# A sparse graph attention kernel: later handovers from VectorE, one search round, and quads at the end

**Profiler page.** One profiled execution on the slowest core, in us unless ns is written; L12 is line 12 of the kernel. 1 busy time (PEld: TensorE's weight loads), 2 busy tenths in 40 slices (PEclk: granted clock), 3 DMA queues, 4 the chain that ended last, 5 costly groups with the idle time before them and its releaser, 6 DMA issues.

```text
span 1216.4 us, 13325 instructions
## 1 busy us (share of the span) xinstructions
PE 787.3 (65%) x3678; PEld 545.2 (45%) x3678; DVE 734.9 (60%) x2084; ACT 554.8 (46%) x421; POOL 528.6 (43%) x495
## 2 busy tenths in 40 slices
PE   3656659486738567756956946856208666887584
PEld 2422237254525345423732722634007556676484
DVE  7443464656675765763754665674427678777854
ACT  5667776465567485787768768511000000000100
POOL 9017644244242504015023033431377777575770
PEclk9985568788769788776876977878658779888787
DMA  9999999698979898999989989800530011111110
GB/s 326 278 287 400 401 408 403 264 353 322 353 268 342 332 402 335 415 410 396 421 332 406 394 336 409 326 7 14 184 122 15 15 27 26 20 22 19 22 20 9
DMA packets 89394, 299.33 MB, mean 246 GB/s; under 512 B 47926, under 2 KB 50110, under 8 KB 57060
## 3 DMA queue, kind: packets, MB, share of 16 engines
q1 hardware_dynamic: 74532, 289.65, 62.9%
q0 software_dynamic: 14144, 8.74, 3.8%
q10 hardware_dynamic: 640, 0.07, 0.0%
HBM read 298.12 MB, written 6.51 MB: 250 GB/s over the span
## 4 chain that ended last, share of the span: by engine, by line
PE 33%; DVE 22%; DMA 14%; issue 10%; ACT 9%; POOL 5%; DVEq 5%; POOLq 1%; SPq 1%; ACTq 0%
PE psS L791 22%; DMA arena<-in_adj 13%; ACT arena L553 8%; PE psC L735 8%; DVE arena L1084 5%; POOL G L491 5%; DVE at_code L956 2%; DVE code L954 2%; DVE work L958 1%; PE psA L762 1%; PE psW L755 1%; DVE room L1107 1%; DVE arena L1159 1%; DVE arena L1157 1%; DVEq L955 1%
## 5 line engine op out<-in xcount | busy, mean ns | idle before, releaser
L491 POOL DMA_INDIRECT G<-table,idx x442 | 481.0, 1088 | 495.4 <-DVE idx L992 288.4
L553 ACT ACTIVATE arena<-arena,minus_half 128x2048 bf16<-128x2048 int32 x252 | 492.6, 1994 | 72.1 <-DMA arena<-in_adj 71.5
L735 PE MATMUL psC<-arena,planes 128*128 128x342 bf16 x1512 | 332.9, 375 | 198.4 <-ACT arena L553 196.3
L791 PE MATMUL psS<-arena,ident 128*128 128x256 f32 (+1 forms) x1468 | 360.5, 410 | 49.9 <-DVE arena L1084 49.9
L791 PEld LDWEIGHTS psS<-arena,ident 128*128 128x128 f32 x1468 | 305.5, 212 | 102.0 <-issue 55.1
L735 PEld LDWEIGHTS psC<-arena,planes 128*128 128x128 bf16 x1512 | 157.5, 113 | 358.3 <-ACT arena L553 206.2
L1084 DVE TENSOR_TENSOR arena<-G,e 128x704 f32<-128x704 f32 (+5 forms) x276 | 215.0, 848 | 79.6 <-PE psS L791 62.7
L954 DVE MAX8 code<-psC 128x8 f32<-128x342 f32 x63 | 32.8, 520 | 226.8 <-PE psC L735 226.8
L571 ACT ACTIVATE e<-e 128x176 f32<-128x176 f32 (+11 forms) x23 | 6.9, 299 | 245.8 <-DVE e L1069 245.8
L781 PE MATMUL psA<-ident,length 128*1 128x128 f32 x46 | 13.1, 384 | 144.2 <-DVE idx L992 97.9
L519 POOL TENSOR_TENSOR rstd<-var,power 128x4 f32<-128x4 f32 (+1 forms) x13 | 16.0, 1234 | 162.9 <-DVE var L1133 141.7
(11 more groups left out here) (153 smaller groups left out, 614.5 us busy)
## 6 DMA issues: line engine op xcount, KB each, us to landing
arena<-in_adj SPq DMA_DIRECT2D x252, 1024.0 KB, 11.9
G<-table,idx POOLq DMA_INDIRECT x442, 4.2
acc<-in_adj SPq DMA_DIRECT2D x8, 512.0 KB, 4.1
acc<-scores SPq DMA_DIRECT2D x8, 512.0 KB, 5.3
arena<-in_adj SPq DMA_DIRECT2D x8, 512.0 KB, 11.1
arena<-scores SPq DMA_DIRECT2D x8, 512.0 KB, 11.8
table<-wh SPq DMA_DIRECT2D x4, 528.0 KB
table<-wh SPq DMA_DIRECT2D x16, 132.0 KB
```

The costliest lines, as they stand in the source:

```text
L491: pool.indirect_dma_start(out=G[b][:, k * ROW:(k + 1) * ROW], out_offset=None, in_=tabs[JOBS[j].layer], in_offset=bass.IndirectOffsetOnAxi ...
L553: act.activation(signs[n % SIGNS][:, 0:PART], ring[n % RING].bitcast(I32), ACT.Sign, bias=minus_half[:, :])\
L735: done = pe.matmul(psC[c][:, 0:WIDTH], planes[part * PER_PART + k], signs[n % SIGNS][:, k * WIDTH:(k + 1) * WIDTH], start=(part == 0 and k ...
L791: done = pe.matmul(psS[h][:, 0:n * F], ident[:, :], prod[nth % 2][:, (k - lo) * n * F:(k - lo + 1) * n * F], start=(k == 0), stop=(k == jo ...
```

**Timings so far.**

| what | value |
|---|---|
| median of 3 runs | 1216.23 us (1216.12 to 1216.24) |
| profiled execution, its own time | 1218.19 us |
| its span | 1216.4 us |
| mean granted TensorE clock | 0.789 |
| busy: PE, DVE, ACT, POOL | 787.3, 734.9, 554.8, 528.6 us |
| HBM | 298.12 MB read, 6.51 MB written |
| load of one part, issue to landing | 11.9 us, x252 |
| chain that ended last: PE, DVE, DMA, issue, ACT | 33, 22, 14, 10, 9% |

**Computes.**

```python
h = jnp.maximum(_layernorm(x, axis=-1), 0.0)
x = x + gat(h, adj, W0, a0)      # W0 used transposed
h = jnp.maximum(_layernorm(x, axis=-1), 0.0)
x = x + gat(h, adj, W1, a1)

def gat(h, adj, W, a):
    Wh = h @ W
    e = leaky_relu((Wh @ a[:64])[:, None] + (Wh @ a[64:])[None, :], 0.2)
    attention = softmax(where(adj > 0, e, -9e15), axis=1)
    return elu(attention @ Wh)
```

**Change tried.**

- A unit has a new number `lag` (3, or 2 from tile 24 on): it is weighed `lag` tiles after it is scored, where it was in the same tile, and TensorE adds up its chunks one or two tiles later, in parts 1 and 3. ScalarE's exponential of the scores comes at the tile in which it is weighed.
- A tail has a new step `finished`, two or three tiles after `scaled`, at which ScalarE takes the ELU's exponential and VectorE goes on; before, these were in the tile after `scaled`. `grown` comes from a table, and `turned` is one or two tiles after it (unit 0's as before).
- A piece of the dense tile is scored by VectorE three tiles ahead of ScalarE's exponential, not two; its load is issued a tile earlier, and the pieces are 3 or 4 tiles apart instead of 3.
- One search round in place of two from tile 24 on, and two in place of three for tiles 1 to 3.
- Tiles 48 to 55 are two quads, not one unit of 8, and the chunks may hold 13 slots of a quad, not 12.
- The list of a unit is made later within VectorE's tile, and its length is read off a tile later.
- The second layer's jobs cover the same tiles with the same slots, in another order.

```diff
--- before.py
+++ after.py
@@ -35,8 +35,8 @@
 SIGNS = 6
 SLOTS = 30
 MOST = 8
-PICKS = 128
-CHUNK = 12 * 4 * F
+PICKS = 64
+CHUNK = 13 * 4 * F
 G4 = 4
 QUADS = TILES // G4
 BUFFERS = 3
@@ -50,6 +50,7 @@
     slots: int
     rounds: int
     scored: int
+    lag: int
 
     @property
     def last(self):
@@ -58,6 +59,14 @@
     @property
     def picks(self):
         return 8 * self.rounds
+
+    @property
+    def weighed(self):
+        return self.scored + self.lag
+
+    def summed(self, at, every):
+        half, part = divmod(at, every // 2) if self.n > G4 else (0, at)
+        return self.weighed + self.lag - 1 + half, 1 + 2 * part
 
 
 @dataclass(frozen=True)
@@ -77,44 +86,44 @@
     unit: int
     half: int
     scaled: int
+    finished: int
     grown: int
     turned: int
 
 
 
 
-UNITS = (Unit(1, 3, 30, 3, 11), Unit(4, 4, 26, 2, 14), Unit(8, 4, 22, 2, 17), Unit(12, 4, 24, 2, 20),
-         Unit(16, 4, 20, 2, 23), Unit(20, 4, 20, 2, 27), Unit(24, 4, 18, 2, 31), Unit(28, 4, 16, 2, 35),
-         Unit(32, 8, 24, 2, 43), Unit(40, 8, 22, 2, 51), Unit(48, 8, 22, 2, 59), Unit(56, 4, 16, 2, 63),
-         Unit(60, 4, 16, 2, 70))
+UNITS = (Unit(1, 3, 30, 2, 11, 3), Unit(4, 4, 26, 2, 15, 3), Unit(8, 4, 22, 2, 18, 3), Unit(12, 4, 24, 2, 21, 3),
+         Unit(16, 4, 20, 2, 25, 3), Unit(20, 4, 20, 2, 29, 3), Unit(24, 4, 18, 1, 32, 2), Unit(28, 4, 16, 1, 36, 2),
+         Unit(32, 8, 24, 1, 44, 2), Unit(40, 8, 22, 1, 52, 2), Unit(48, 4, 18, 1, 55, 2), Unit(52, 4, 16, 1, 59, 2),
+         Unit(56, 4, 16, 1, 63, 2), Unit(60, 4, 16, 1, 67, 2))
 KEPT = [sum(u.slots for u in UNITS[:k]) for k in range(len(UNITS) + 1)]
 STEPS = 80
 
 
 PIECES = 8
 PIECE = N // PIECES
-DENSE_AT = [8 + 3 * k for k in range(PIECES)]
-JOINED = DENSE_AT[-1] + 5
-
-
+DENSE_AT = (10, 14, 18, 22, 26, 30, 33, 37)
+JOINED = DENSE_AT[-1] + 6
+
+
+GROWN = {1: 27, 2: 30, 3: 33, 4: 37, 5: 40, 6: 42, 7: 45, 0: 50, 8: 53, 9: 61, 10: 63, 11: 67, 12: 70, 13: 74}
 TAILS = []
-for u in (1, 2, 3, 4, 5, 6, 0, 7, 8, 9, 10, 11, 12):
+for u, grown in GROWN.items():
     unit = UNITS[u]
     if u == 0:
-        TAILS.append(Tail(0, 0, 0, JOINED + 2, JOINED + 4, JOINED + 5))
-    elif unit.n == G4:
-        at = unit.scored + 3
-        TAILS.append(Tail(unit.first // G4, u, 0, at, at + 2, at + 3))
+        TAILS.append(Tail(0, 0, 0, JOINED + 3, JOINED + 5, grown, grown + 1))
     else:
-        at = unit.scored + 4
-        TAILS += [Tail(unit.first // G4 + h, u, h, at, at + 4, at + 5 + h) for h in range(2)]
-POWERS = (1, 2, 3, 4, 5, 6, 0, 7, 8, 9, 10, 11, 12)
-POW_AFTER = {3: (1,), 4: (2,), 5: (3, 4), 6: (5,), 7: (6, 0, 7), 9: (8,), 10: (9,), 12: (10, 11, 12)}
-
-ALWAYS_0 = (16, 14, 12, 12, 10, 10, 10, 8, 12, 12, 12, 6, 6)
+        at = unit.weighed + unit.lag - 2 + unit.n // G4
+        TAILS += [Tail(unit.first // G4 + h, u, h, at, at + unit.lag + h, grown + h, grown + h + unit.lag - 1)
+                  for h in range(unit.n // G4)]
+POWERS = tuple(GROWN)
+POW_AFTER = {4: (1,), 5: (2,), 6: (3,), 7: (4, 5, 6), 8: (7, 0), 9: (8,), 11: (9,), 12: (10,), 13: (11, 12, 13)}
+
+ALWAYS_0 = (16, 14, 12, 12, 10, 10, 10, 8, 12, 12, 6, 6, 6, 6)
 JOBS = [Job(0, u.first, u.n, u.slots, ALWAYS_0[k], k, (KEPT[k], KEPT[k + 1])) for k, u in enumerate(UNITS)]
-LAYER_1 = ((4, 6, 30, 16), (8, 9, 24, 12), (6, 8, 26, 14), (9, 10, 22, 12), (10, 11, 22, 12), (11, 13, 20, 10),
-           (1, 2, 26, 14), (2, 3, 22, 12), (0, 1, 30, 16), (3, 4, 24, 12))
+LAYER_1 = ((8, 9, 24, 12), (4, 6, 30, 16), (6, 8, 26, 14), (9, 10, 22, 12), (10, 12, 22, 12), (12, 14, 20, 10),
+           (2, 3, 22, 12), (1, 2, 26, 14), (0, 1, 30, 16), (3, 4, 24, 12))
 for lo, hi, slots, always in LAYER_1:
     JOBS.append(Job(1, UNITS[lo].first, UNITS[hi - 1].last + 1 - UNITS[lo].first, slots, always, -1, (KEPT[lo], KEPT[hi])))
 ONES = len(UNITS)
@@ -197,8 +206,8 @@
         over_n = sb("over_n", [P, 1])
         code = sb("code", [P, PICKS])
         at_code = sb("at_code", [P, PICKS], U32)
-        bases = {2: sb("bases_2", [P, 16 * MOST]), 3: sb("bases_3", [P, 24 * 3])}
-        work = sb("work", [P, 9 * PICKS])
+        bases = {1: sb("bases_1", [P, 8 * MOST]), 2: sb("bases_2", [P, 16 * G4])}
+        work = sb("work", [P, max(9 * PICKS, 2 * WIDTH)])
         masks, top_bit, valid = (work[:, k * 2 * PICKS:(k + 1) * 2 * PICKS] for k in range(3))
         bit_at = work[:, 6 * PICKS:8 * PICKS].bitcast(I32)
         place_of = work[:, 8 * PICKS:9 * PICKS]
@@ -427,13 +436,13 @@
                 if behind == TABLED + 1:
                     store_mean(0)
                 for k in range(PIECES):
-                    if (t, part) == (DENSE_AT[k] - 1, 3):
+                    if (t, part) == (DENSE_AT[k] - 2, 3):
                         load_dense_0(k)
                 for n, tail in enumerate(TAILS):
-                    if (t, part) == (tail.turned + 1, 3):
+                    if (t, part) == (tail.turned + 2, 3):
                         store_rows(n)
             for n, tail in enumerate(TAILS):
-                if (tail.turned + 1) * PARTS + 3 - PARTS >= STREAM - RING:
+                if (tail.turned + 2) * PARTS + 3 - PARTS >= STREAM - RING:
                     store_rows(n)
             store_mean(1)
 
@@ -601,24 +610,24 @@
 
             def after_part(t, part):
                 if part == 0:
+                    for u, unit in enumerate(UNITS):
+                        if unit.weighed == t:
+                            exp(u)
+                    for i, tail in enumerate(TAILS):
+                        if tail.finished == t:
+                            elu_exp(i, G4)
                     if t - 3 in DENSE_AT:
                         dense_exp(DENSE_AT.index(t - 3))
+                    if t == JOINED + 2:
+                        dense_scales(0)
+                if part == 1:
+                    for i, tail in enumerate(TAILS):
+                        if tail.turned == t - 1:
+                            copy_turned(QUADS + i)
                 if part == 2:
                     for i, tail in enumerate(TAILS):
-                        if tail.turned == t - 1:
+                        if tail.turned == t - 2:
                             copy_rows(QUADS + i, tail.quad * G4)
-                    for i, tail in enumerate(TAILS):
-                        if tail.scaled == t - 1:
-                            elu_exp(i, G4)
-                if part == 3:
-                    for u, unit in enumerate(UNITS):
-                        if unit.scored == t - 1:
-                            exp(u)
-                    for i, tail in enumerate(TAILS):
-                        if tail.turned == t:
-                            copy_turned(QUADS + i)
-                    if t == JOINED + 1:
-                        dense_scales(0)
 
             act.wait_ge(set_up, 1)
             square(0)
@@ -826,30 +835,23 @@
                 taken["flags"] = 1
                 pe.matmul(turned, over_all[:, :], ident[:, :], start=True, stop=True).then_inc(over_turned, 1)
 
-            def chunk_at(u, at):
-
-                unit, every = UNITS[u], len(chunks_of(u))
-                if unit.n > G4:
-                    return [(2, 0), (2, 2), (3, 1), (3, 3)][at * 4 // every]
-                return [(2, 2), (3, 1), (3, 1)][at]
-
             def after_part(t, part):
+                if part == 0 and t - 5 in DENSE_AT:
+                    dense_products(DENSE_AT.index(t - 5))
                 for u, unit in enumerate(UNITS):
                     for at in range(len(chunks_of(u))):
-                        if (t - unit.scored, part) == chunk_at(u, at):
+                        if (t, part) == unit.summed(at, len(chunks_of(u))):
                             sum_chunk(u, at)
-                if part == 0:
+                if part == 1:
+                    for i, tail in enumerate(TAILS):
+                        if tail.turned == t:
+                            turn_features(QUADS + i)
+                if part == 2:
+                    if t - 3 in DENSE_AT:
+                        turn_dense(DENSE_AT.index(t - 3))
                     for i, tail in enumerate(TAILS):
                         if tail.turned == t - 1:
                             multiply(QUADS + i, 1)
-                if part == 2:
-                    if t - 3 in DENSE_AT:
-                        turn_dense(DENSE_AT.index(t - 3))
-                    if t - 4 in DENSE_AT:
-                        dense_products(DENSE_AT.index(t - 4))
-                    for i, tail in enumerate(TAILS):
-                        if tail.turned == t:
-                            turn_features(QUADS + i)
                 if part == 3:
                     for u, unit in enumerate(UNITS):
                         if unit.last == t - 1:
@@ -911,7 +913,7 @@
                 dve.memset(mean_key[:, t:t + 1], float(t * KEYS + MEAN_ROW + 1))
             for t in range(TILES + 1):
                 dve.memset(limits[:, t:t + 1], float(t * KEYS))
-            for rounds, n in ((2, MOST), (3, 3)):
```

(26 more changed lines are left out.)

**Effect.** The edit saved 5.9% of the run time.

The changed kernel took 1144.59 us (1143.95 to 1145.44, 4 runs) against 1216.24 us measured beside it: ratio 0.9408, 95% interval 0.9391 to 0.9425, or 71.6 us less. The two profiled executions have spans of 1216.4 and 1142.8 us, 73.6 us apart (that of the kernel before was 2 us over its median), and they split at two moments: the end of ScalarE's last sign (the stream is in) and GpSimd's first gather of the second layer.

A forecast was written before the change was run, and what follows sets the result against it. The prediction took the 16 DMA engines as the floor under the adjacency stream; from 1216 us it subtracted 41 us for the stream and 2 us for what follows, giving 1173 us, 8 times in 10 between 1151 and 1201 us.

The forecast's parts named there:

- The DMA engines are the floor of the stream: First 790 us: the 16 DMA engines bound the adjacency stream; filling their share to 1.03 yields at most 64 us.
- Two thirds of that come back, 41 us: In the adjacency stream: of the 64 us DMA shortfall, two thirds, about 41 us, were expected back.
- Behind the stream and in the second layer, 2 us together: After the stream: last quad scored three steps sooner, second layer's first gather shorter; together given 2 us.
- Tails piling up behind the stream, the way to a slower kernel: Behind the stream: quads' tails pile up; stream gains only 10 us, end grows 20 us: 1226 us; slower, chance 0.07.
- ScalarE's handovers in program order empty the DMA engines: From 200 to 790 us: ScalarE's 151 us of stops empty the DMA engines; later handovers give about one tile more.
- The three search passes are off the path by themselves: On VectorE: dropping three passes for 40 tiles saves about 62 us busy time, off the path, but makes VectorE less late.

**Why the prediction was right in direction and short in size.**

The forecast was 1173 us (1151 to 1201); measured were 1144.6 us, below the range. The forecast gain was 43 us, the measured one 71.6.

- *The DMA engines are the floor of the stream, and 64 us is the most that can be had there, by filling the DMA share to 1.03.* Borne out. The stream gave back 56.9 us, and 61.3 us with the scores weighed in their own tile; between 200 and 400 us the DMA share went from 0.85 to 1.02. The Trainium skill (Perfetto Trace Analysis, Roofline) bounds a core that is active alone by its 16 DMA engines, at about 435 GB/s; the trace stays below it: from 200 us on the full stretches moved 409 to 411 GB/s, gathers beside them, and from 60 to 200 us, at a share of 1.03, 374 to 375.
- *Two thirds of that come back, 41 us.* This step failed by its size: the term was 56.9 us, 16 us more. The share was a guess that no row carried (and two thirds of 64 us are 43, not 41).
- *Behind the stream and in the second layer, 2 us together.* This step failed too, and missed most for its size: it was 10.0 + 6.8 = 16.8 us. With tiles 48 to 55 put back as one unit and the second layer's old job order, those two stages took 17.2 and 6.9 us longer and the stream the same. The diff showed both changes; the shorter first gather (24 slots in place of 30) was named and given almost nothing. Tails piling up behind the stream, the way to a slower kernel, show only there: the stretch behind the stream took 82.1 us against 74.9 before the change, with the unit also scored one step later.
- *ScalarE's handovers in program order empty the DMA engines, and about one more tile for each frees them.* Half right. The stops were there (54.1, 50.4 and 46.7 us from 200 to 790 us) and the parts signed go with them, but they stand in for each other, and most of them also end without the extra tile. With the dense schedule alone the dense stop of 50.4 us vanished and the transpose's grew from 34.5 to 49.0 us (200 to 500 us). Taking the dense schedule or the late features out of the changed kernel cost nothing measurable (ratios 0.9412 and 0.9399 against 0.9408); taking the late weighing out gained (0.9316). The Trainium skill (PSUM — Partial Sum Buffer, Engine vs sequencer instructions) has the queues of ScalarE and VectorE as strict FIFO, and the trace agrees: behind an exponential that had waited 16.5 us, six signs ran in a row in 11.5 us, their loads landed.
- *The three search passes are off the path by themselves, but make VectorE less late.* The first half is wrong. With the shorter search alone the kernel before took 1188.8 against 1218.9 us beside it; without it the changed kernel took 1169.0 us, ratio 0.9592 against 0.9408. From 600 us on the loads ran at 399 GB/s with it alone, 372 before.

The main cause of the measured gain is that ScalarE, whose signs free the buffers of the stream, no longer stands waiting for VectorE, or for TensorE behind it. From 200 to 500 us it stood 112.5 us for anything but a load before the change and 0 after it, and 166 of the stream's 252 parts of 1 MB instead of 147 were signed by 500 us. The SyncE queue, which issues the loads, stood 58.7 us for VectorE in the same stretch, on the small loads of the dense pieces, and 0 after. At the 2.76 us that the changed kernel took for each part from there on (86 parts in 237.3 us) these 19 parts are 52 us, most of the stream's 56.9; the kernel before took 2.80 us for each, so the second half hardly changed. Eleven kernels ran, these two and nine with pieces of the change put in or taken out, and these waits sort them: 112.5, 101.8, 83.8 and 55.5 us go with 147, 151, 156 and 158 parts, and 31.6 us or less with 164 to 166.

Once the units' work is spread over VectorE's tiles, most of these waits are gone without the extra tile of a handover. Before, one tile held the scores of one unit, the ELU of another, the list of a third, a dense piece and the weighing: 24.7 us without a stop in tile 27, against about 10 us for the loads of a tile and a ring of 6 parts, a tile and a half. After, the time between searches in tiles 12 to 31 was at most 16.2 us. With the old feature handover put back in the changed kernel the wait for the transpose was 1.0 us (34.5 before the change), with the old dense schedule that for the dense maximum 9.6 us (50.4), and with the old dense and ELU handovers together 17.9 and 10.1 us (50.4 and 25.2). In the kernel before, the new dense schedule and feature handover together left 55.5 us of waits and 158 parts. The length of the longest tile alone doesn't measure this: with those two it was 26.2 us, more than before, and the changed kernel has one of 21.0 us later in the stream. What all seven kernels at 164 to 166 parts share, and the other four lack, is that the units are scored at new tiles, their features are grown later (those of tiles 4 to 7 in tile 27, not 19), their lists are made later within a tile and their chunks may hold 13 slots. No kernel had one of these alone, so which of them brings the gain stays open.

In the second half of the stream, with the units of 8, the shorter search is worth 16.8 us and the ELU's room (taken out together with the dense handover) 21.9 us: so much later did the last sign come without them. The pace there hardly changed even so; 4.4 us of the stream are what the late weighing costs, and what else slowed it stays open. Behind the stream the quads for tiles 48 to 55 with the new job order are worth 17.2 us, 2.3 of them by the shorter first list of the second layer; without them it took 82.1 us, with them 64.9, and 74.9 before the change.

One part of the change works against it. With the scores weighed in their own tile again, all else kept, the kernel took 1133.65 us, ratio 0.9316 against 0.9408. In the stream the late weighing and sums of a unit of 8 left the loads at 250 GB/s for 31 us, and 399 in those 31 us without, but the last sign came only 4.4 us sooner; 6.3 us more were gained behind the stream.

**What to carry to other kernels.**

Where engines pass work along in program order under a stream, look at what the engine that frees the stream's buffers waits for, and at how the work of the engine it waits for lies in time, not at a busy share: VectorE was busy about as long from 200 to 500 us before and after (194 and 195 of 300 us), while ScalarE's waits for anything but a load went from 112.5 us to none. Spread the lumps first; a stop that an engine shows can be only the first of several waiting in line, so put each handover back alone before it is believed. And cost every stage that a diff touches, the ones behind the stream too, from its own rows.

**What the runs showed that was not expected.**

- The SyncE queue stood 58.7 us between 200 and 500 us on the dense pieces' loads in the kernel before and 16.7 us in the changed kernel with the old dense schedule, where loads kept 408 GB/s: with four such stops of up to 10.0 us 165 parts had begun by 500 us, against 166.
- From 500 to 600 us the changed kernel is slower than the one before: its loads ran at 366 GB/s against 409.
- Two fixes overlap: the shorter search alone took 24.7 us off the stream and the rest of the change alone 40.0 us, 64.7 us together, but both gave 56.9 us. 64 us was the bound worked out from the DMA shares.
